# Target attention: layer 2 takes the high part's products first and runs one step of the loop sooner

### What is the reference?

```python
att_in = concatenate([q, keys, q - keys, q * keys], axis=-1)   # 512 per key
h = relu(att_in @ W1 + b1)                                     # 256
h = relu(h @ W2 + b2)                                          # 128
scores = (h @ W3 + b3)[..., 0]
scores = where(mask > 0, scores, -10000.0)
probs = softmax(scores, axis=-1) * (mask > 0)
denom = probs.sum(axis=-1, keepdims=True)
probs = where(denom > 0, probs / maximum(denom, 1e-12), 0)
out = einsum('bn,bnd->bd', probs, keys)
```

### Which lines change?

Layer 2 and its emptying, the scores, the hiding, exponentials, sums and pooling all have lags one lower, and the late steps of the last groups move with them. Layer 2 now waits for the high part ahead of its first product, does the four products with the high part, waits for the low part, and does the last two. Layer 1, its emptying, the split and the finding of masked keys (apart from that of the last two groups) keep their lags. The pairs taken whole (the last two) keep their two products.

```diff
-LAG_LAYER2 = 5
-LAG_HIDDEN2 = 5
-LAG_SCORE = 7
-LAG_SCORE_HURRIED = 6
+LAG_LAYER2 = 4
+LAG_HIDDEN2 = 4
+LAG_SCORE = 6
+LAG_SCORE_HURRIED = 5
 
 LAG_MASKED = 5
-LAG_HIDE = 8
-LAG_EXPS = 9
-LAG_SUMS = 9
-LAG_POOL = 13
-
-HURRIED_LAG = {LAG_HIDE: 7, LAG_EXPS: 8, LAG_SUMS: 8, LAG_POOL: 12}
+LAG_HIDE = 7
+LAG_EXPS = 8
+LAG_SUMS = 8
+LAG_POOL = 12
+
+HURRIED_LAG = {LAG_HIDE: 6, LAG_EXPS: 7, LAG_POOL: 11}
...
-    LATE_MASKED_STEP = {FIRST_BY_PE: N_PAIRS - 1, FIRST_BY_PE + 1: N_PAIRS}
-    LATE_HIDE_STEP = {FIRST_BY_PE: N_PAIRS + 2}
-    LATE_SUMS_STEP = {FIRST_BY_PE: N_PAIRS + 3}
+    LATE_MASKED_STEP = {FIRST_BY_PE: N_PAIRS - 2, FIRST_BY_PE + 1: N_PAIRS - 1}
+    LATE_HIDE_STEP = {FIRST_BY_PE: N_PAIRS + 1}
+    LATE_SUMS_STEP = {FIRST_BY_PE: N_PAIRS + 2}
...
-                parts = [(w, x[:, b], h) for h in range(HALVES) for w, x in
-                         ((w2_high, hidden1_high), (w2_low, hidden1_high), (w2_high, hidden1_low))]
+                parts = [*((w, hidden1_high[:, b], h) for h in range(HALVES) for w in (w2_high, w2_low)),
+                         *((w2_high, hidden1_low[:, b], h) for h in range(HALVES))]
...
-                    wait_low1(pe, pair)
+                    wait_high1(pe, pair)
...
                 for n, (w, x, h) in enumerate(parts):
+                    if n == 2 * HALVES:
+
+                        wait_low1(pe, pair)
                     last = nc.tensor.matmul(layer2_ps[:, ps, 0:W], w[:, h], x[:, h],
                                             start=(n == 0), stop=(n == len(parts) - 1))
```

### What did one profiled run look like?

How to read it: one execution, slowest core, us unless ns; L and a number is a source line. 1 busy time by engine, 2 the same in 40 slices (tenths; PEclk the granted TensorE clock), 3 DMA queues, 4 the chain that set the end, 5 groups by cost and what they waited for, 6 DMA issues and landing times.

```text
span 191.9 us, 3688 instructions; the slowest of 8 cores (189.0 to 191.9 us)
## 1 busy us (share of the span) xinstructions
PE 182.4 (95%) x1077; PEld 167.4 (87%) x1077; DVE 175.6 (91%) x536; ACT 170.2 (89%) x433; POOL 7.8 (4%) x12
## 2 busy tenths in 40 slices
PE   7699999999999999999999999999999999999950
PEld 7589999979997999889997999799979999797430
DVE  2559999989999999999999999999999999988785
ACT  3179999969998899999999999999999999998665
POOL 2000000000000000000000000000000000000173
PEclk9999999999999999999999999999999999999995
DMA  5999950000379307870698039750860174003810
GB/s 162 218 303 322 318 208 2 0 0 5 67 204 281 141 25 184 243 246 3 132 248 306 9 41 206 233 212 5 127 219 5 12 186 152 0 1 54 246 58 3
DMA packets 8035, 25.84 MB, mean 135 GB/s; under 512 B 1496, under 2 KB 2384, under 8 KB 8016
## 3 DMA queue, kind: packets, MB, share of 16 engines
q1 hardware_dynamic: 8016, 25.62, 48.5%
HBM read 25.46 MB, written 0.16 MB: 133 GB/s over the span
## 4 chain that ended last, share of the span: by engine, by line
PE 82%; DMA 8%; POOL 2%; ACT 2%; issue 2%; SPq 1%; DVE 1%; POOLq 0%; ACTq 0%; DVEq 0%
PE layer_ps L725 44%; PE layer_ps L747 33%; PE score_ps L763 5%; DMA spread<-kept_dram 4%; DMA first_sb<-first 3%; POOL spread L412 2%; ACT hidden L447 1%; PE layer_ps L711 1%; DMA kept_dram<-kept 1%; POOLq L150 0%; SPq L354 0%; ACT spread L470 0%; DVE kept L602 0%; DVE spread L628 0%; ACT exps L480 0%
## 5 line engine op out<-in xcount | busy, mean ns | idle before, releaser
L447 ACT ACTIVATE hidden<-layer_ps,biases 128x200 f32<-128x200 f32 x256 | 94.2, 521 | 7.4 <-PE layer_ps L725 7.3
L725 PE MATMUL layer_ps<-keys,user_weights 128*128 128x200 f32 x512 | 98.5, 336 | 0.3 <-ACT hidden L447 0.3
L725 PEld LDWEIGHTS layer_ps<-keys,user_weights 128*128 128x128 f32 x512 | 89.0, 191 | 5.1 <-issue 4.5
L561 DVE TENSOR_TENSOR hidden_low<-hidden,hidden_high 128x800 fp32r<-128x800 f32 x62 | 61.3, 988 | 1.4 <-ACT hidden_high L456 1.1
L456 ACT CAST hidden_high<-hidden 128x800 fp32r<-128x800 f32 x61 | 59.4, 973 | 0.6
L544 DVE SCALAR_TENSOR_TENSOR user_weights<-first_sb,key_weights 128x256 f32<-128x256 f32 x128 | 55.9, 479 | 1.4 <-PE layer_ps L725 1.3
L747 PE MATMUL layer_ps<-hidden_high,w_high 128*128 128x400 f32 x124 | 51.5, 415 | 0.0
L747 PE MATMUL layer_ps<-hidden_low,w_high 128*128 128x400 f32 x124 | 42.7, 345 | 0.0
L747 PE MATMUL layer_ps<-hidden_high,w_low 128*128 128x400 f32 x124 | 42.7, 344 | 0.0
L462 ACT ACTIVATE hidden<-layer_ps,second_sb 128x400 f32<-128x400 f32 x48 | 35.2, 734 | 1.5 <-PE layer_ps L747 1.5
L628 DVE SCALAR_TENSOR_TENSOR spread<-keys,spread 128x200 f32<-128x200 f32 x98 | 31.7, 362 | 0.0
(11 more groups left out here) (45 smaller groups left out, 65.2 us busy)
## 6 DMA issues: line engine op xcount, KB each, us to landing
keys<-keys_t SPq DMA_DIRECT2D x15, 800.0 KB, 12.8
spread<-kept_dram SPq DMA_DIRECT2D x28, 402.0 KB, 8.1
keys<-keys_t SPq DMA_DIRECT2D x4, 200.0 KB, 6.2
first_sb<-first SPq DMA_DIRECT2D x1, 448.0 KB, 3.2
mask_int<-mask SPq DMA_DIRECT2D x28, 3.1 KB
kept_dram<-kept SPq DMA_DIRECT2D x28, 3.1 KB
second_sb<-second SPq DMA_DIRECT2D x1, 129.5 KB, 5.9
first_sb<-first SPq DMA_DIRECT2D x1, 128.0 KB, 5.7
```

The source lines that it names most:

```text
L447: last = nc.scalar.activation(hidden1[:, b, h, users(s)], layer1_ps[:, ps, h, users(s)], ACT.Relu, bias=biases[:, h, user:user + 1])
L561: nc.vector.tensor_tensor(hidden1_low[:, b], hidden1[:, pair % HIDDEN1_BUFS], hidden1_high[:, b].bitcast(F32), ALU.subtract).then_inc(low1 ...
L725: last = nc.tensor.matmul(layer1_ps[:, ps, h, users(s)], user_weights[:, b, s, h * P:(h + 1) * P], keys[:, pair, users(s)], start=True, st ...
```

### What were the times without the change?

| | |
|---|---|
| time, median of 3 runs | 193.41 us |
| profiled execution, span of its slowest core | 191.9 us |
| the other cores | 189.0 to 191.6 us |
| TensorE busy with matmuls | 182.4 us, 95% |
| VectorE busy | 175.6 us, 91% |
| ScalarE busy | 170.2 us, 89% |
| TensorE's share of the chain that ended last | 82% |
| ScalarE's waits for layer 1, 20 to 170 us | 5.6 us in 14 |
| VectorE's waits for the high part, 20 to 170 us | 1.1 us in 7 |

### Faster or slower?

Slower: a run takes 1.2% more time than it did.

The changed kernel takes 195.93 us against 193.61 us (medians of all four runs of each), a ratio of 1.0118 with a 95% interval of 1.0076 to 1.016: slower by 1.2%, outside the range that was forecast. In one of the four runs of each kernel one die ran slower, at a lower granted clock; without that run the medians are 195.79 and 193.41 us, and the ratios, the intervals and the times in the experiments leave such runs out, so that some kernels there have one or two times and no interval.

What follows compares the result with a forecast made beforehand. The prediction took TensorE's own work to bound the middle, so only the tail could win: -0.5 us there plus about 0.3 of stalls turns 193.41 into 193.2 us, range 191.7 to 195.0.

Steps and rivals of the forecast that it cites:

- The middle gives nothing: From 15 us to layer 2's end TensorE's own work bounds the kernel; the same six products one step sooner win nothing.
- The slack of the low part: 0.55 us left before layer 2 needs the low part; 0.47 us late at the last groups' exponentials, stalls 0 to 0.9 us.
- strongest other side: Thinner slack stalls layer 2 about 0.5 us in each of seven groups, and early on: about 197.5 us; over 2% slower, 0.05.
- The tail: After layer 2, GpSimd's first product comes up to 2.4 us sooner, exponentials at 183.6 not 184.12: some 0.5 us off.

### Why was the prediction wrong?

The forecast was 193.2 us with 191.7 to 195.0: no change. It came out at 195.93 us against 193.61, slower by 1.2%.

**The main cause.** TensorE waits for the low part, the input of the last two of layer 2's six products, which VectorE makes. In the first 16 pairs VectorE also empties layer 2's bank, and its program has this ahead of the low part of the next pair. With layer 2 one step sooner that closes a ring: layer 2 of a pair, its emptying on VectorE, the low part of the next pair, layer 2 of the next pair. VectorE can't get ahead in it, and has 0.36 us to spare in a step. Three steps hold more than that besides (the fills of the row selector with the masked score 1.22 us, the first group's sums 0.97 us, the first pooling 0.57 us), and TensorE, which before ran from 12.5 us to the end of its loop without a gap, loses 0.90, 0.79 and 0.42 us. With the low part made ahead of the emptying for these pairs, and nothing else changed, 2.2 us come back and the time is that of the kernel before, a ratio of 1.0009 (0.9982 to 1.0036). With the fills alone taken out of the loop, 0.9 us come back (1.0055).

**The middle gives nothing: right.** The forecast said that TensorE bounds the loop and that the same six products one step sooner win nothing. TensorE's plain step stayed at 2.44 to 2.45 us. The new order of the products with the old lags took 164.75 us from the first to the last layer 2, against 164.80: neither gain nor cost to speak of.

**The slack of the low part: the step that failed.** The forecast put TensorE's waits for the low part at 0.3 us (0 to 0.9), and only at the last group's exponentials, after sizing the slack as 0.55 us on a step at 159 us, where ScalarE empties layer 2. At the exponentials there was no wait: VectorE no longer waited 0.48 us for them, and the low part was ready 0.26 us ahead of its need. The 2.11 us fell in the steps of the first 16 pairs instead. The forecast did name that place (VectorE empties layer 2 ahead of the low part there), but only within its strongest other side, 0.5 us in each of seven groups. That gives 193.41 + 3.5 = 196.9 us; the rest of its 197.5 was to come early on and had no rows behind it, and no row of those steps was put against the need. VectorE's extra work in the three steps could have been read from the trace before as well, step by step, and put against the spare time of a plain step with VectorE's emptying in it.

A smaller slip in the same sum went the other way and made the waits too long: the low part was taken to be wanted 0.73 us after layer 2 starts, four products at 0.18 us each. The first and the fifth product of a layer 2 in the trace before:

```profile
159.87 0.48 PE L747 MATMUL layer_ps<-hidden_high,w_high 128*128 128x400 f32 x1
...
160.74 0.34 PE L747 MATMUL layer_ps<-hidden_high,w_low 128*128 128x400 f32 x1
```

The fifth starts 0.87 us after the first (0.88 us in the step of the exponentials, from 171.33 to 172.21, and as much after the change), so the slack of that step was 0.69 us and not 0.55, and the low pass at the exponentials 0.32 us late and not 0.47.

**What wasn't seen at all: 0.55 us ahead of group 7's scores.** Before, pair 59's second hidden layer was emptied by ScalarE in a step with no high part to make. One step sooner it falls into the step of pair 61, whose high part is made at once and stands ahead of it, and the scores wait. With the two exchanged on ScalarE the distance from layer 2's start to the scores fell from 1.87 to 1.32 us and TensorE's loop was 0.5 us shorter.

**The tail: the size right by luck, the reason wrong.** 0.5 us was forecast, and behind the last layer 2 the slowest core took 0.50 us less (11.93 to 11.43 us). But it was to come from GpSimd's first product, which was read as waiting for group 7's inverses and so as up to 2.4 us sooner. The row for it names VectorE's pooling (`[178.94 <-DVE spread L628]`), which stands behind the inverses in VectorE's program, and the same row after the change names it too. GpSimd began 0.98 us after layer 2's end, against 0.81 before: the lags that moved, moved with layer 2. What shrank was GpSimd's wait of 0.64 us for the spread weights of group 6, whose transfer was issued at nearly the same time (173.72 and 173.88 us) while the rest came 2.6 us later. So it is no gain of the change but some of the loss given back, and only on cores where that transfer was late: the four cores that had not waited for it had a tail of 11.25 to 11.27 us before and of 11.42 to 11.45 after, some 0.2 us longer. That this is the reason rests on the traces of the eight cores; no run took it apart.

The sum as measured, on core 6: first layer 2 at 13.71 in place of 15.16 us, which is the 1.24 us of a layer 1 now behind it and 0.21 us for a head that ended sooner; the loop 2.86 us longer; the tail 0.50 us shorter. -0.21 + 2.86 - 0.50 = 2.15 us, and the spans are 191.9 and 194.0 us.

The lags alone, with the old order of the products, took 206.22 us, a ratio of 1.0639. The low part is then wanted at the start of layer 2, and the ring turned in 2.99 us where TensorE's work is 2.44: the reordering takes back some four fifths of the price of the shorter lag (9.99 of 12.83 us), but in this kernel there was nothing that the shorter lag could win.

The Trainium skill, in "TensorE: Matmul & The Clock Gate", section "Step-by-step: what each phase is for", says that only TensorE takes instructions out of order, and only weight loads ahead of running matmuls, while the matmuls keep program order. The trace agrees as far as it shows: in the changed kernel's wait at 27 us the weight load stood still for 0.98 us and the matmul for 0.65 us, both released by the low part at 27.62 us, and the products of the next layer 1, which needed nothing of it, began only at 28.09 us.

### What carries over to other kernels?

When a stage of a software pipeline (a loop in which each engine works on a different pair) is moved a step sooner, list for each engine what stands in its program between the new producer and its consumer, in each distinct phase of the loop; a slack read from one step says nothing of a phase in which another engine does the emptying. Where one engine has both the release of a stage and the input of the next in one step, put the input first: that order was worth 2.2 us of 194 here. In this kernel the engine that bounds the loop never paused, so a shorter lag could win nothing in the loop, and all that it could do there was add waits.

### What did the runs show of the hardware?

Here a wait cost TensorE more than its producer was late. In the three steps the first product with the low part started some 0.04 us after the low pass ended, and from there to the next layer 1 took 0.47, 0.48 and 0.49 us where it takes 0.36 us without a wait (24.38 to 24.74). So each of these waits cost some 0.15 us above the lateness itself.

The loop on TensorE was reproducible to a degree that the time of a run isn't: 164.80 to 164.81 us on eight cores before, 168.86 to 168.90 after, while the first layer 2 starts anywhere from 12.95 to 15.16 us before. In both profiles the slowest core was the one whose first layer 2 came last, and effects of 0.5 us were read from this stretch of the traces where the times alone left them open.
